# Gram-Schmidt on 32x32 inner products held in PSUM, in the conditioning stage of a transformer block

**Trace summary.** How to read it: one execution, slowest core, us unless ns; L and a number is a source line. 1 busy time by engine, 2 the same in 40 slices (tenths; PEclk the granted TensorE clock), 3 DMA queues, 4 the chain that set the end, 5 groups by cost and what they waited for, 6 DMA issues and landing times. The chain is left out here.

```text
span 2522.7 us, 45817 instructions
## 1 busy us (share of the span) xinstructions
PE 2330.3 (92%) x14700; PEld 1700.0 (67%) x14764; DVE 1675.5 (66%) x2928; ACT 1296.6 (51%) x2304; POOL 1191.6 (47%) x720
## 2 busy tenths in 40 slices
PE   7359989978999999999999999869999999999999
PEld 2137667656666666666666666557787877878787
DVE  7846656637889989898898989745444444444443
ACT  4314333337888888888888888732211112121121
POOL 3432332319988988889988989311000010000100
PEclk9669999989999999999999999979999999999999
DMA  5138888889999999999999999352201111011100
GB/s 192 48 122 289 301 277 281 300 322 396 338 335 343 352 330 338 336 365 332 328 336 371 330 332 328 128 149 88 79 30 58 62 46 54 29 58 62 46 34 17
DMA packets 243554, 540.11 MB, mean 214 GB/s; under 512 B 30113, under 2 KB 83361, under 8 KB 243489
## 3 DMA queue, kind: packets, MB, share of 16 engines
q1 hardware_dynamic: 234274, 526.74, 59.1%
q10 hardware_dynamic: 9216, 12.59, 1.5%
HBM read 421.76 MB, written 117.47 MB: 214 GB/s over the span
## 5 line engine op out<-in xcount | busy, mean ns | idle before, releaser
L963 POOL TENSOR_TENSOR b_bias<-b_bias,b_mask 128x1024 f32<-128x1024 f32 x448 | 946.7, 2155 | 148.9 <-DMA b_mask<-mask_scratch 75.0
L1060 ACT ACTIVATE b_prob<-b_bias,b_negmax 128x1024 f32<-128x1024 f32 x512 | 588.3, 1149 | 99.8 <-DVE b_negmax L1122 96.7
L1122 DVE CUSTOM_DVE_ANT_0 b_bias<-b_p_s,b_bias 128x1024 f32<-128x1024 f32 x512 | 620.2, 1211 | 28.5 <-POOL b_bias L963 17.7
L1131 DVE COPY b_probt<-b_p_tb 128x512 f32<-128x512 f32 x512 | 352.8, 689 | 100.8 <-PE b_p_tb L999 100.8
L1470 ACT ACTIVATE f_act_f<-f_p_h,f_b 128x512 f32<-128x512 f32 x128 | 87.3, 687 | 582.2 <-PE f_p_h L1383 582.2
L981 PE MATMUL b_p_s<-b_key,b_q 128*128 128x512 f32 x1024 | 366.6, 439 | 19.1 <-DMA b_q<-q_scratch 13.4
L1331 POOL TENSOR_TENSOR f_yb<-f_y,f_b 128x512 f32<-128x512 f32 x32 | 41.2, 1286 | 719.8 <-DVE f_y L1498 713.8
L999 PEld LDWEIGHTS b_p_ta<-k_ident,b_prob 128*128 128x128 f32 x2048 | 235.5, 141 | 132.5 <-issue 87.3
L999 PE MATMUL b_p_ta<-k_ident,b_prob 128*128 128x128 f32 x2048 | 314.9, 276 | 8.9 <-ACT b_probt L1069 4.0
L999 PE MATMUL b_p_tb<-k_ident,b_prob 128*128 128x128 f32 x2048 | 323.0, 280 | 0.0
L1069 ACT ACTIVATE b_probt<-b_p_ta 128x512 f32<-128x512 f32 x512 | 299.4, 585 | 17.3 <-PE b_p_ta L999 7.9
(11 more groups left out here) (192 smaller groups left out, 3105.2 us busy)
## 6 DMA issues: line engine op xcount, KB each, us to landing
b_bias<-in_fside_Bx16xSxS SPq DMA_DIRECT2D x512, 512.0 KB, 5.7
b_key<-k_scratch SPq DMA_DIRECT2D x64, 512.0 KB, 5.9
b_q<-q_scratch SPq DMA_DIRECT2D x64, 512.0 KB, 6.7
q_scratch<-a_out_hi SPq DMA_DIRECT2D x64, 256.0 KB, 2.4
q_scratch<-a_out_lo SPq DMA_DIRECT2D x64, 256.0 KB, 2.5
k_scratch<-a_out_hi SPq DMA_DIRECT2D x64, 256.0 KB, 3.8
k_scratch<-a_out_lo SPq DMA_DIRECT2D x64, 256.0 KB, 3.8
c_xin<-in_x SPq DMA_DIRECT2D x4, 2048.0 KB, 11.0
```

The source lines that it names most:

```text
L963: pool.tensor_tensor(bias[:, buf, :], bias[:, buf, :], mask[:, r, :], ALU.add).then_inc(masked, 1)
L1060: act.activation(prob[:, j % NPROB, :], bias[:, j % NBIAS, :], ACT.Exp, bias=negmax[:, h % 2, col:col + 1], scale=-1.0, accum_out=total[:, ...
L1122: dve.tensor_tensor_reduce(bias[:, j % NBIAS, :], p_s[j % 2][:, :], bias[:, j % NBIAS, :], -1.0, NO_KEY, ALU.add, ALU.min, negmax[:, h % 2 ...
L1131: dve.tensor_copy(probt[:, h % 2, r // 2, NKC // 2:NKC, t * P:(t + 1) * P], p_tb[j % 2][:, :].rearrange("p (c n) -> p c n", n=P)).then_inc ...
```

**Starting point.**

| what | value |
|---|---|
| time, median of 3 runs | 2520.57 us (2516.33 to 2523.42) |
| the profiled execution, its time | 2524.43 us |
| the profiled execution, its span | 2522.7 us |
| mean granted TensorE clock | 0.962 |
| PE busy | 2330.3 us (92%) |
| DVE busy | 1675.5 us (66%) |
| ACT busy | 1296.6 us (51%) |
| POOL busy | 1191.6 us (47%) |

**Reference program.**

```python
def gram_schmidt(X):                       # X is 512 x 32
    for i in range(32):
        q = Q[:, i] / (norm(Q[:, i]) + 1e-8)
        Q[:, i] = q
        Q[:, i+1:] -= outer(q, q @ Q[:, i+1:])
    return Q
...
basis    = gram_schmidt(U) @ gram_schmidt(V).T          # U, V: 512 x 32
h1       = relu(x.mean(axis=1) @ gate_w1.T + gate_b1)
strength = sigmoid(h1 @ gate_w2.T + gate_b2) * sigmoid(safety_score)
x        = x + strength * (((x @ basis) @ basis.T[:, :32]) @ resp_w.T + resp_b + safety_bias)
...
scale, shift = split(silu(sin_emb(timestep)) @ W_ada + b_ada)   # one row of 1024 for each batch
x = layer_norm(x) * (1 + scale) + shift                 # then attention and feed forward
```

**Change tried.** Gram-Schmidt no longer works on the rows of 512 columns. TensorE forms the inner products of the 64 columns of U and V once, and VectorE keeps a `state` of 64 rows and 64 columns in PSUM: the negated inner products beside the identity, on which each step works, so that the right half gathers the factors that turn U and V into their bases. After the loop the factors are picked out, and four small matrix products give the core of `m4`. The ada product gives four rows, one for each batch, with the bias added by one more product of a single row. The biases are loaded for four rows. Eleven small loads are issued by ScalarE, seven ahead of its Sin and four behind its Silu. The weights go through two buffers, loaded ahead of x and between its batches. The pooling of a batch's sum goes between the sums, and the last sum is emptied behind the loop.

```diff
+        rows = k.sb("rows", [2 * R, R, 2 * R])
+        picked = k.sb("picked", [2 * R, R, R])
...
+        state = p_st[0:2 * R, 2 * R:4 * R]
+        p_mixed, p_core = p_st[0:R, 4 * R:6 * R], p_st[0:R, 6 * R:7 * R]
+        p_gmix, p_vtv, p_core4 = p_w1[R:2 * R, 0:R], p_w1[0:R, R:2 * R], p_w1[0:R, 2 * R:3 * R]
+        SUM_AT = (17, 22, 27)
...
+            load_w(0)
+            load_w(1)
+            load_x(0)
+            load_x(1)
+            load_w(2)
+            load_w(3)
+            load_x(2)
+            load_w(4)
+            load_x(3)
+            load_w(5)
+            sp.wait_ge(ada_out, 2)
+            sp.wait_ge(done, 1)
+            sp.dma_start(scratch["cond"], cond[:, :]).then_inc(stored, 16)
...
-            for n in range(2 * B):
-                b, half = divmod(n, 2)
-                pool.wait_ge(ada_out, n + 1)
-                part = cond[:, b, half * D:(half + 1) * D]
-                pool.tensor_tensor(part, part, bada[:, half * D:(half + 1) * D], ALU.add).then_inc(ada_added, 1)
             for n, (src, c0) in enumerate(splits):
-                pool.wait_ge(wraw_in, 16 * (n + 1))
+                pool.wait_ge(wraw_in[n % 2], 16 * (n // 2 + 1))
...
+            def sum_x(b):
+                pe.wait_ge(x_in[b % 2], 16 * (b // 2 + 1))
+                if b < 2:
+                    pe.wait_ge(ada_out, 2)
+                else:
+                    pe.wait_ge(sum_set, b - 1)
+                for t in range(NQT):
+                    last = pe.matmul(p_row[b % 2][0:1, :], ones[:, 0:1], xin[:, b % 2, t, :], start=t == 0, stop=t == NQT - 1)
+                last.then_inc(sum_ps, 1)
+
+            def pool_x(b):
+                pe.wait_ge(sum_set, b + 1)
+                for c in range(KC):
+                    last = pe.matmul(p_small[:, c * B + b:c * B + b + 1], sums[0:1, b, c * P:(c + 1) * P], ones[0:1, 0:1],
+                                     start=True, stop=True)
+                last.then_inc(pooled_ps, 1)
...
+                last = pe.matmul(p_st[0:2 * R, 0:2 * R], uv[:, c, :], uv[:, c, :], start=c == 0, stop=c == KC - 1)
+            last.then_inc(gram_ps, 1)
...
+            for half in range(2):
+                cols = slice(half * D, (half + 1) * D)
                 for c in range(KC):
-                    last = pe.matmul(p_ada[n % 2][:, :], emb[:, c, b:b + 1].to_broadcast([P, P]),
-                                     wada[:, c, half * D:(half + 1) * D], start=c == 0, stop=c == KC - 1)
-                last.then_inc(ada_ps, 1)
+                    pe.matmul(p_row[half][0:B, :], emb[:, c, :], wada[:, c, cols], start=c == 0, stop=False)
+                pe.matmul(p_row[half][0:B, :], ones[0:1, :], bada[0:1, cols], start=False, stop=True).then_inc(ada_ps, 1)
...
+            sum_x(0)
+            for b in range(1, B):
+                sum_x(b)
+                pool_x(b - 1)
+            pool_x(B - 1)
...
+            pe.matmul(p_small[0:B, 64:65], hid[:, :], gw2[:, 0:1], start=True, stop=True).then_inc(gate_ps, 1)
+
+            pe.wait_ge(mixt_set, 1)
+            pe.wait_ge(uvt_set, 1)
+            pe.matmul(p_gmix, gram[R:2 * R, :], mixt[R:2 * R, :], start=True, stop=True).then_inc(gmix_ps, 1)
+            pe.matmul(p_mixed[:, 0:R], mixt[0:R, :], uvt[0:R, 0:R], start=True, stop=True)
+            pe.transpose(p_mixed[:, R:2 * R], mixt[0:R, :], keep["ident"][0:R, 0:R]).then_inc(mixed_ps, 1)
+            pe.wait_ge(gmix_set, 1)
+            pe.matmul(p_vtv, mixt[R:2 * R, :], gmix[R:2 * R, :], start=True, stop=True).then_inc(vtv_ps, 1)
+            pe.wait_ge(mixed_set, 1)
             pe.wait_ge(vtv_set, 1)
-            pe.matmul(p_ada[1][0:R, 0:R], vtv[:, :], uvt[0:R, 0:R], start=True, stop=True).then_inc(core_ps, 1)
+            pe.matmul(p_core, vtv[:, :], mixed[:, 0:R], start=True, stop=True).then_inc(core_ps, 1)
             pe.wait_ge(core_set, 1)
+            pe.matmul(p_core4, mixed[:, R:2 * R], core[:, :], start=True, stop=True).then_inc(core4_ps, 1)
+            pe.wait_ge(core4_set, 1)
...
+            act.dma_start(tok[:, :], io["itok_B_34_63"].partition_broadcast(P)).then_inc(tok_in, 16)
+            act.dma_start(freq[:, :], io["freq"]).then_inc(freq_in, 16)
+            act.dma_start(bada[:, :], io["L1_cond_b_ada"].rearrange("(o n) -> o n", o=1)).then_inc(bada_in, 16)
+            act.dma_start(rw[:, :, :], io["L0_cond_resp_w"].rearrange("(c p) r -> p c r", p=P)).then_inc(rw_in, 16)
+            act.dma_start(w1[:, :], io["L0_cond_gate_w1"]).then_inc(w1_in, 16)
+            act.dma_start(rbias[:, 0, :], io["L0_cond_resp_b"].partition_broadcast(B)).then_inc(rb_in, 16)
+            act.dma_start(rbias[:, 1, :], io["L0_cond_safety_bias"].partition_broadcast(B)).then_inc(rb_in, 16)
...
+            act.dma_start(gw2[:, :], io["L0_cond_gate_w2"].rearrange("o p -> p o")).then_inc(gate_in, 16)
+            act.dma_start(gb1[:, :], io["L0_cond_gate_b1"].rearrange("(p o) -> p o", o=1)).then_inc(gate_in, 16)
+            act.dma_start(gb2[:, :], io["L0_cond_gate_b2"].partition_broadcast(B)).then_inc(gate_in, 16)
+            act.dma_start(safety[:, :], io["condB_safetyscore"].rearrange("(b o) -> b o", o=1)).then_inc(gate_in, 16)
+
+            def empty_sum(b):
+                act.wait_ge(sum_ps, b + 1)
+                act.activation(sums[0:1, b, :], p_row[b % 2][0:1, :], ACT.Copy).then_inc(sum_set, 1)
+
             for i in range(R):
                 act.wait_ge(row_set, i + 1)
...
-
...
+                act.activation(norm[:, i:i + 1], rows[:, i, i:i + 1], ACT.Sqrt, scale=-1.0).then_inc(norm_set, 1)
+                if i == 12:
+                    act.wait_ge(ada_ps, 2)
+                    act.wait_ge(ones_set, 1)
+                    act.activation(cond[:, 0:D], p_row[0][0:B, :], ACT.Identity, bias=ones[0:B, 0:1]).then_inc(ada_out, 1)
+                    act.activation(cond[:, D:2 * D], p_row[1][0:B, :], ACT.Copy).then_inc(ada_out, 1)
+                if i == 14:
                     act.wait_ge(w1t_ps, 1)
                     act.activation(w1t[:, :, :], p_w1[:, :].rearrange("p (c n) -> p c n", c=KC), ACT.Copy).then_inc(w1t_set, 1)
...
+                if i == 15:
                     act.wait_ge(rw_ps, 1)
                     act.activation(keep["rw"][:, :], p_rw[:, :], ACT.Copy).then_inc(rw_hi, 1)
...
+                if i in SUM_AT:
+                    empty_sum(SUM_AT.index(i))
+            empty_sum(B - 1)
+            act.wait_ge(pooled_ps, B)
+            act.activation(pooled[:, :], p_small[:, 0:KC * B], ACT.Copy).then_inc(pooled_set, 1)
+            act.wait_ge(hid_ps, 1)
+            act.wait_ge(gate_in, 64)
+            act.activation(hid[:, :], p_small[:, 32:32 + B], ACT.Relu, bias=gb1[:, :], scale=1.0 / S).then_inc(hid_set, 1)
+            act.activation(gate[:, 1:2], safety[:, :], ACT.Sigmoid).then_inc(gate_set, 1)
             act.wait_ge(gate_ps, 1)
...
+            act.activation(gate[:, 0:1], p_small[0:B, 64:65], ACT.Sigmoid, bias=gb2[:, :]).then_inc(gate_set, 1)
...
+            dve.wait_ge(gram_ps, 1)
             dve.wait_ge(eye_set, 2)
-            dve.wait_ge(later_set, 2)
+            for q in range(2):
+                mine, own = slice(q * R, (q + 1) * R), slice(q * R, (q + 1) * R)
+                link(dve.tensor_scalar(state[mine, 0:R], p_st[mine, own], -1.0, None, ALU.mult))
+                link(dve.tensor_copy(gram[mine, :], p_st[mine, own]))
+            link(dve.tensor_copy(state[:, R:2 * R], eye[:, :]))
             for i in range(R):
-                dve.stream_shuffle(row[:, :], uvt[:, :], [i] * R).then_inc(row_set, 1)
-                dve.wait_ge(row_set, i + 1)
...
+                dve.stream_shuffle(rows[:, i, :], state, [i] * R).then_inc(row_set, 1)
                 dve.wait_ge(norm_set, i + 1)
-                link(dve.tensor_scalar(normeps[:, :], norm[:, :], 1e-8, None, ALU.add))
-                link(dve.reciprocal(inv[:, i:i + 1], normeps[:, :]))
...
-                link(dve.tensor_scalar(coef[:, 1:2], coef[:, 0:1], inv[:, i:i + 1], inv[:, i:i + 1], ALU.mult, ALU.mult))
-                link(dve.scalar_tensor_tensor(uvt[:, :], row[:, :], coef[:, 1:2], uvt[:, :], ALU.mult, ALU.add))
-            link(dve.tensor_tensor_reduce(dot_junk[:, 0:R], inv[:, :], eye[:, :], 1.0, 0.0, ALU.mult, ALU.add, own[:, :]))
-            dve.tensor_scalar(uvt[:, :], uvt[:, :], own[:, 0:1], None, ALU.mult).then_inc(ortho, 1)
...
+                link(dve.tensor_scalar(normeps[:, i:i + 1], norm[:, i:i + 1], 1e-8, None, ALU.add))
+                link(dve.reciprocal(inv[:, i:i + 1], normeps[:, i:i + 1]))
+                if i < R - 1:
+                    link(dve.tensor_scalar(coef[:, 0:1], state[:, i:i + 1], inv[:, i:i + 1], inv[:, i:i + 1], ALU.mult, ALU.mult))
+                    dve.wait_ge(row_set, i + 1)
+                    link(dve.scalar_tensor_tensor(state, rows[:, i, :], coef[:, 0:1], state, ALU.mult, ALU.add))
+                if i == 0:
+                    dve.wait_ge(uvt_ps, 1)
```

(172 more changed lines are left out.)

18 lines of the change are left out of this document (removed).

**Effect.** Change in run time: -2.4%.

The changed kernel took 2457.60 us (median of 4 runs, 2455.54 to 2459.42); the kernel before took 2518.79 us beside it. The ratio is 0.9755, with a 95% interval of 0.9737 to 0.9773: 61.2 us less by the medians. Timed a second time beside another experiment (2463.58 against 2519.38 us) it gave 0.9774 (0.9755 to 0.9794), 55.8 us less.

The account below looks back on a forecast made before the run. The prediction took VectorE's orthogonalisation loop to set the conditioning stage's length. Start about 15 us, 32 steps 45, products some 10 and barrier about 3 put the next stage near 74; 2520.6 - 60 = 2460.6, forecast 2461 us, range 2448 to 2474.

Parts of the forecast that it names:

- 60 us gone from the conditioning stage and nothing behind it changed: Whole kernel: next stage begins near 74 us where it was 134.76; later stages stay, so 2520.6 - 60 = 2460.6 us.
- Nearly all of a step of before is work over 512 columns: Old orthogonalisation loop, 3.66 us a step: shuffle, dot product, squared norm on ScalarE and a 1.04 us update fill nearly all.
- A step of about 1.4 us, priced from the small operations of before: New loop: root 0.20, two reciprocal-like operations 0.31, coefficient 0.27, shuffle and update 0.45 together, hand-overs 0.2; 45 us for 32.
- The loop starts at about 15 us, because ScalarE issues DMAs ahead of its first square root: Start of the conditioning loop: claimed later than before, at about 15 us, through ScalarE's DMA issues.
- The loop ends near 61 us: End of the 32 steps in the conditioning stage: start at about 15 us, 45 us of steps, end near 61 us.
- Ten more us for the picking of the factors and the small products up to m4, the folded basis, and three to the next stage: Behind the loop: factors and small products some 10 us, barrier about 3; next stage begins near 74 us.
- The last token sum near 61 us, the gate near 70: Other path, on TensorE: sums take 32.5 us, last near 61 us, gate about 70; a late sum holds up a step.
- The weight splits move early and are off the path: GpSimd's weight splits in the conditioning stage: claimed to move early and be off the path; no size given.
- Not faster, about 2526 us, if PSUM or GpSimd's traffic kept the steps at 3.7 us: Loop steps on PSUM slowed by GpSimd's traffic or late sums, later start; chances 0.02 for same, 0.01 for slower.

**Why the prediction was right in its sum, and which step of it missed.**

The forecast was 2461 us (2448 to 2474), with 60 us gone from the conditioning stage and nothing behind it changed. Measured were 2457.6 and, a second time, 2463.6 us; the stage lost 59.3 us (134.76 to 75.45 us). The mechanism, short steps in place of long ones, was right. That the sum came within 2 us of the stage is partly luck: counted from the first square root, the loop began 3.4 us earlier than forecast and took 6.2 us longer, and the tail was 0.4 us shorter.

The main cause is a pair. A Gram-Schmidt step works on 64 columns in place of 512, needs no pass that squares a row, and takes 1.49 us where it took 3.66 in the mean; and the weights are loaded early in two buffers, so that GpSimd's splits end inside the shorter loop. Neither is worth much alone. With the new loop put into the kernel before, the kernel took 2505.9 us and the stage ended at 116.4 us, set by GpSimd: its weight splits ran until 108.9 and the bias rows, which it makes behind them, until 113.1. With everything but the loop changed it took 2518.9 us, as before. With everything changed but the weights still loaded late, it took 2492.5 us with the stage ending at 106.2. In stage time: 18.4 us for the loop, 10.2 for the rows and the other small parts, 30.7 for the early weights, taken in this order; in another order the shares differ.

- **Nearly all of a step of before is work over 512 columns.** Too strong: square root, addition, reciprocal and coefficient took 0.77 us of a step and are still there. An unstretched step of before took 3.19 us; the mean of 3.66 holds waits beside GpSimd as well. The forecast's price of the new step does not rest on this sentence.
- **A step of about 1.4 us, priced from the small operations of before.** Right: 1.49 us, with shuffle and update 0.50 us together where 0.45 was estimated.
- **The loop starts at about 15 us, because ScalarE issues DMAs ahead of its first square root.** This step missed. The first square root ran at 11.65 us, not later than before (12.21). The seven issues ahead of the Sin moved its table load from 0.79 to 4.29 us, but the Sin waited for VectorE until 8.4 us (8.55 before). The issues of the last four loads (8.65 to 10.33 us) ran beside a table load (8.63 to 9.91) and the Silu, so at most 0.2 us of them stood in front of the square root's own table load at 10.35.
- **The loop ends near 61 us.** It ended at 62.9. From the first square root the 32 steps took 51.2 us, not 45: 32 x 1.49 is 47.7, and the two steps that waited for a late token sum added 3.7. The other small differences, the shorter last step among them, cancel. The forecast named this wait and put no term for it into the loop; the early start paid for it.
- **Ten more us for the picking of the factors and the small products up to m4, the folded basis, and three to the next stage.** Measured 11.3 and 1.3 us, 12.6 in all. 3.6 of them are a wait of VectorE for TensorE, which had the pooling and the gate queued ahead of the small products. Without it picking and products took 7.7 us: they were cheaper than forecast, and a wait that the forecast had not named at this place filled the gap.
- **The last token sum near 61 us, the gate near 70.** 65.3 and 70.4 us. The last sum came 4 us late, and the gate in time. The sums started only at 31.7, because ScalarE emptied the two PSUM banks of the ada product, which the sums reuse, only in step 12 of the loop; with that moved to step 7 the stage ended at 68.3 us and the kernel took 2450.7 us.
- **The weight splits move early and are off the path.** Right for the changed kernel, but the forecast gave them no part in the gain. Half of it hangs on them: put back late, they cost 30.7 us of the stage.
- **Not faster, about 2526 us, if PSUM or GpSimd's traffic kept the steps at 3.7 us.** The price is too low: by the forecast's own terms (start at 15, 32 x 3.7, tail of 13) the stage would end at 146.4 us and the time would be near 2532. It did not happen, and PSUM worked the other way. All 31 updates took 279 to 282 ns, those beside GpSimd's splits too. With the state in SBUF they took 275 to 2932 ns, 680 in the mean, and the kernel took 2470.1 us. The stretched updates of the kernel before (742 to 2510 ns) show the same, with both of their tensors in SBUF. The Trainium skill, "SBUF — State Buffer", section "Who interferes with whom", states that a VectorE instruction with two SBUF inputs contends with a GpSimd instruction that reads SBUF, while one with at most one SBUF input, outside the two-port modes, does not. By that rule, the trace agrees: of its two tensors the update read only the row from SBUF once the state lay in PSUM, and it never stretched.

**What to carry to other kernels.**

Before a serial loop is shortened, look where every other engine of the stage stands when the loop would end: here GpSimd's splits ended at 112.8 us, only 13 us ahead of the old loop's last step, and the new loop alone ran into them. Shorten the loop and start the second chain early together, and judge them together, since one at a time they gave 15.7 us and nothing. Once the loop is short, look for work that waits in an engine's fixed order for no need of its own: moving one emptying ahead by five steps gave another 5.6 to 7.1 us of the stage.

**What the runs showed of the hardware.**

- An update of 64 rows over 64 columns took 0.28 us and one over 512 columns 0.74; a shuffle 0.22 and 0.71. An eighth of the columns left about a third of the time.
- A VectorE update with two SBUF tensors that began beside GpSimd's work lasted until that work ended, up to 2.93 us for 0.28 us of work (over 512 columns it ended 0.5 us behind a split, 2.51 us for 0.74); with one of the tensors in PSUM all 31 took 279 to 282 ns.
- ScalarE's queue issued four DMAs at 8.65 to 10.33 us while a table load of 1.28 us and an activation ran, so that these issues cost its chain 0.2 us at most (10.14 to 10.35).
- TensorE, idle for 8.7 us ahead of the token sums, ran the first of them at a granted clock of 0.52 (31.7 to 36 us), near the 1.2 GHz level, and at 1.00 (2.4 GHz) after that until 65 us.
